# Gate weights sent through main memory and applied to the finished hidden product, instead of being spread by TensorE and applied ahead of the value

## The edit

The gate weights are turned in one transpose for the four items of a group (64 rows of item and expert), copied to `combT`, written to a tensor in main memory, and read back by ten transfers per group. A transfer takes one expert of each of one or two tiles and repeats its row of 512 weights over 64 partitions. `weigh` moves behind `times_value` and multiplies the hidden product in place with these weights. `spread_comb`, the 0/1 matrix `pick`, the split of the weights into parts and `preset_comb` go. The bank of a piece is free once its activation has read it. The weights of tiles 0 and 1 have buffers of their own; those of tiles 2 to 7 lie over `pT`, which is free after the last item's attention. `rden` has two buffers; the attended items stay in one bank. The turned inputs of the first group use the bank `front` instead of `acc_ps`. The order lists of all engines are new (not shown in full).

```diff
+CW_READS = ((0, 1), (1, 2), (2, 4), (4, 6), (6, 8))
...
+            for g in range(NG):
+                sp.wait_ge(combT_ok, g + 1)
+                sp.dma_start(spread_d[g].rearrange("e n t -> n e t"), combT[:, g, :]).then_inc(cw_out[g], 16)
+                sp.wait_ge(cw_out[g], 16)
+                for i, (k0, k1) in enumerate(CW_READS):
+                    if g:
+                        sp.wait_ge(gw_ok, k1)
+                    elif k0 == CW_OWN:
+                        sp.wait_ge(pv_mm, NB)
+                    for e in range(2):
+                        rows = spread_d[g].rearrange("(k e) n t -> e k (n t)", e=2)[e:e + 1, k0:k1, :]
+                        sp.dma_start(cw_rows(e, k0, k1), rows.to_broadcast([HID, k1 - k0, FT])).then_inc(cw_in[g][i], 16)
...
-            def preset_comb(n):
-                pool.memset(combT[:, :, :].bitcast(F32), 0.0).then_inc(comb_set, 1)
-                pool.wait_ge(mask_in, 16)
-                pool.tensor_copy(pick.rearrange("p (e h) -> p e h", e=EXPERTS), mask_s[:, HEADS + 3 * QD:].unsqueeze(2).to_broadcast(
-                    [128, EXPERTS, HID])).then_inc(pick_ok, 1)
...
-            def weigh(q):
-                s = q % TBUF
-                dve.wait_ge(c_mm, among(q, ROUTED))
-                if q >= TBUF:
-                    dve.wait_ge(hv_ok, q - TBUF + 1)
-                dve.tensor_tensor(ga[:, s, :], (ga if q < SILU_FROM else th)[:, s, :], hin_bank(q), ALU.mult).then_inc(gw_ok, 1)
...
+            def weigh(q):
+                s = q % HBUF
+                dve.wait_ge(hv_ok, q + 1)
+                wait_weights(dve, q)
+                dve.tensor_tensor(hid[:, s, :], hid[:, s, :], cw(TILE_OF[q]), ALU.mult).then_inc(gw_ok, 1)
...
             def turn_comb(g):
-                pe.wait_ge(parts_ok, 2 * g + 2)
-                for i in range(GROUP):
-                    last = pe.transpose(misc(g)[0:2 * EXPERTS, TOK * i:TOK * i + TOK],
-                                        comb_parts[:, GROUP * g + i].rearrange("p a e -> p (a e)").bitcast(F32), ident_s[:, :])
-                last.then_inc(combT_mm, 1)
-
-            def spread_comb(q):
-
-                k = TILE_OF[q]
-                wait_activated(pe, q)
-                pe.wait_ge(combT_ok, q // HT + 1)
-                pe.wait_ge(pick_ok, 1)
-                pe.matmul(hin_bank(q), pick[:, 128 * k:128 * k + 128], combT[:, q // HT, :], start=True, stop=True).then_inc(c_mm, 1)
+                pe.wait_ge(comb_ok, g + 1)
+                if g == 0:
+                    pe.wait_ge(vz_ok, NB)
+                pe.transpose(comb_bank(g)[0:GROUP * EXPERTS, 0:TOK], comb[:, GROUP * g:GROUP * g + GROUP, :].rearrange("p n e -> p (n e)"),
+                             ident_s[:, :]).then_inc(combT_mm, 1)
...
                     if last is not None and done is hin_mm:
-                        wait_weighed(pe, last)
+                        wait_activated(pe, last)
```

The part of TensorE's list around the first group's weights, before and after:

```diff
-shifted:23 project_out:6 turn_comb:0 attend:7 hidden:1 project_out:7 down:0 turn_ffn:2 spread_comb:1
-hidden:2 turn_ffn:3 hidden:3 gate:1 spread_comb:2 hidden:4 down:1 spread_comb:3 hidden:5
+shifted:23 project_out:6 attend:7 hidden:1 turn_comb:0 project_out:7 down:0 turn_ffn:2 hidden:2
+hidden:3 hidden:4 turn_ffn:3 hidden:5 gate:1 down:1 hidden:6 down:2 hidden:7
```

## The computation

```python
x = x + attention(layernorm(x), ctx)          # 16 heads, then w_out and b_out
xf = layernorm(x)
g = sigmoid(xf @ gate_w.T)                    # 16 experts
topv, topi = top_k(g, 4)
combine = scatter(topv / sum(topv))           # 4 weights above zero per token
hin = einsum('td,edh->eth', xf, e_win)
vin = einsum('td,edh->eth', xf, e_vin)
h = silu(hin) * vin * combine.T[:, :, None]
routed = einsum('eth,ehd->td', h, e_wout)
shared = silu(xf @ ws_in) * (xf @ vs_in) @ ws_out
return x + shared + routed
```

## Baseline

| | |
|---|---|
| time, median of 3 | 111.11 us (111.04 to 111.33) |
| profiled execution | 111.17 us, span 109.1 us on the page |
| TensorE (PE) busy | 100.0 us, 92% of the span |
| VectorE (DVE) busy | 78.4 us, 72% |
| ScalarE (ACT) busy | 62.4 us, 57% |
| GpSimd (POOL) busy | 60.4 us, 55% |
| moved by DMA | 5.96 MB |

### Its profile

One profiled execution on the slowest core, in us unless ns is written; L12 is line 12 of the kernel. 1 busy time (PEld: TensorE's weight loads), 2 busy tenths in 40 slices (PEclk: granted clock), 3 DMA queues, 4 the chain that ended last, 5 costly groups with the idle time before them and its releaser, 6 DMA issues. The chain is left out here.

```text
span 109.1 us, 2616 instructions; the slowest of 8 cores (108.4 to 109.2 us)
## 1 busy us (share of the span) xinstructions
PE 100.0 (92%) x932; PEld 82.7 (76%) x932; DVE 78.4 (72%) x188; ACT 62.4 (57%) x123; POOL 60.4 (55%) x70
## 2 busy tenths in 40 slices
PE   6999599998899988999998979999989999999990
PEld 6999478787688867879877638778677888888870
DVE  5546998786998669697898852899991766979111
ACT  0434717976477688799586255965566283546020
POOL 5370742689999898795910477074748185404000
PEclk9999999999999999999999999999999999999999
DMA  2536028144187879000000000000000000030003
GB/s 63 108 80 119 6 73 190 51 121 87 33 173 194 195 170 293 18 0 6 0 0 6 0 3 0 0 0 0 0 6 0 0 0 0 0 96 0 0 0 96
DMA packets 7844, 5.96 MB, mean 55 GB/s; under 512 B 1073, under 2 KB 7065, under 8 KB 7833
## 3 DMA queue, kind: packets, MB, share of 16 engines
q1 hardware_dynamic: 7236, 5.47, 20.1%
q10 hardware_dynamic: 597, 0.35, 1.7%
HBM read 3.08 MB, written 0.52 MB: 33 GB/s over the span
## 5 line engine op out<-in xcount | busy, mean ns | idle before, releaser
L467 POOL TENSOR_TENSOR hid_lo<-hid,hid_hi 128x512 fp32r<-128x512 f32 x14 | 18.1, 1303 | 21.6 <-ACT hid_hi L592 21.6
L333 POOL TENSOR_TENSOR kz<-qk_in,mask_s 112x1232 fp32r<-112x1232 f32 x7 | 15.7, 2261 | 4.6 <-DMA qk_in<-qk_part 4.6
L539 ACT ACTIVATE pT<-exp_ps 128x512 f32<-128x512 f32 (+1 forms) x24 | 13.4, 593 | 3.9 <-PE exp_ps L884 3.9
L669 DVE TENSOR_REDUCE mx<-score_ps 128x8 f32<-128x616 f32 x16 | 12.8, 798 | 1.9 <-PE score_ps L863 1.3
L592 ACT CAST hid_hi<-hid 128x512 fp32r<-128x512 f32 x16 | 9.9, 620 | 6.6 <-DVE hid L750 4.1
L884 PE MATMUL exp_ps<-qk_in,kz 112*128 112x128 f32 (+1 forms) x96 | 12.4, 265 | 0.0
L884 PEld LDWEIGHTS exp_ps<-qk_in,kz 112*128 112x128 f32 (+1 forms) x96 | 10.4, 169 | 2.2 <-issue 1.2
L675 DVE RECIPROCAL rden<-pv_ps 128x128 f32<-128x128 f32 x8 | 7.6, 954 | 4.4 <-PE pv_ps L899 4.4
L863 PE MATMUL score_ps<-kz,qk_in 96*128 96x308 f32 x32 | 8.3, 340 | 2.6 <-DVE qk_in L635 1.5
L779 PE MATMUL score_ps<-warm_s 128*128 128x128 f32 x34 | 7.5, 396 | 1.0 <-POOL warm_s L409 1.0
L779 PEld LDWEIGHTS score_ps<-warm_s 128*128 128x128 f32 x34 | 6.8, 298 | 1.1 <-POOL warm_s L409 1.0
(11 more groups left out here) (177 smaller groups left out, 261.5 us busy)
## 6 DMA issues: line engine op xcount, KB each, us to landing
qk_in<-qk_part SPq DMA_DIRECT2D x9, 128.0 KB, 3.3
qk_in<-qk_part SPq DMA_DIRECT2D x9, 77.0 KB, 2.9
win_f<-in_win SPq DMA_DIRECT2D x2, 288.0 KB, 4.3
vin_f<-in_vin SPq DMA_DIRECT2D x2, 288.0 KB, 5.7
wout_f<-in_wout SPq DMA_DIRECT2D x2, 288.0 KB, 6.0
x_s<-in_x SPq DMA_DIRECT2D x2, 128.0 KB, 2.7
x_s<-in_x SPq DMA_DIRECT2D x1, 256.0 KB, 4.5
out<-win_f SPq DMA_DIRECT2D x1, 256.0 KB, 2.3
```

The lines of the kernel that those rows point to most:

```text
L333: return eng.tensor_tensor(kz[:, n % 4, :, :].rearrange("p u (l k) -> p u l k", l=QUART), qk_in[:, j, :, 2 * TOK + KEYS * i:2 * TOK + KEYS ...
L467: pool.tensor_tensor(hid_lo[:, s, :], hid[:, s, :], hid_hi[:, s, :].bitcast(F32), ALU.subtract).then_inc(pool_lo_ok, 1)
L539: act.activation(pT[rows, n % 2, 4 * c:4 * c + 4, :], exp_bank(i)[rows, :].rearrange("p (t q) -> p t q", t=4), ACT.Exp, scale=SCALE).then_ ...
L669: dve.tensor_reduce(mx[:, n, 8 * h:8 * h + 8].rearrange("p (u l) -> p u l", u=2), score_ps.rearrange("p (u c) -> p u c", u=2)[:, :, 0:QUAR ...
```

## A guess before measuring

TensorE was taken to set the pace in the feed-forward part. From 111.1 us, about 6 us leaving TensorE and 2 us added for a stall gave 107.1; the prediction was 107.0 us, range 104.8 to 109.6.

## Measured

The kernel now needs 1.0% more time.

The kernel with the change takes 112.3 us (median of 20 runs) against 111.09 us for the kernel before, a ratio of 1.0102 (95% interval 1.008 to 1.0124): 1% slower, where 107.0 us was forecast. Some executions of any kernel run disturbed on one die, at a lower clock and for longer; they count in the medians and not in the ratios, so the two can differ a little.

The account below looks back on a forecast made before the run.

Parts of the forecast that it names:

- The new orders count as 0, give or take 1 us: Attention part: its new order lists were counted as changing the time by 0, give or take 1 us.
- VectorE's work is about the same: Feed-forward part: VectorE's work was taken as about the same after the change, with no time added for it.
- Together about 6 us: Feed-forward part: 16 spreading products (3.5 to 5.0 us), fewer turning transposes (about 1) and a 0.78 us wait leave TensorE.
- The stall for late weights: First group's weights, turned later and sent through main memory, reach TensorE late: 1 to 2 us, once.
- the second group's weights have slack: Feed-forward part, second group: its gate weights were said to have slack, so no stall was counted for them.
- Slow reads: Rival: repeated weight reads arrive late, TensorE waits 0.8 us or more per first-group tile, about 112.5 us; slower given 0.10.

## Review

### Why the prediction was wrong

The change was forecast to bring the kernel from 111.1 to 107.0 us, and it takes 112.3 us. The main cause is that taking the spreading off TensorE is paid for twice elsewhere. The new order lists, which hide the trip of the gate weights through main memory, cost 3.2 us, and the weighing, which now reads both its inputs from SBUF and collides there with GpSimd, costs 1.8 us. Without either the new mechanism takes 107.25 us (ratio 0.9656): a run with the order lists of the kernel before, no transfers of weights, and an operation with one input in place of the weighing. With the new lists in place of the old ones that run took 110.47 us (0.9944), and with a multiplication of two inputs from SBUF in the operation's place 112.49 us (1.0106). Together that is 5.0 us, and 107.3 + 5.0 = 112.3 us.

The forecast was a sum: 111.1, less about 6 for what leaves TensorE, plus up to 2 for a stall, nothing for the rest. Term by term:

- **"The new orders count as 0, give or take 1 us"** is the step that failed by most: 3.2 us. It looked at what the new lists say of the attention part, and not at what they do behind it. Of the 3.2 us, 2.4 lie behind the first hidden piece, on every core. There the new list has the turn of the second group's gate weights one hidden piece earlier, and TensorE waits for them there, 0.8 us in the run with one input and no trip and 1.72 us in the kernel after, and it waits for other engines besides. With the old lists that run shows no wait of TensorE from 70 to 100 us. But this wait is only a part: with no weighing and no transfers it is gone, and the new lists still took 109.12 us, 1.9 us more than the old ones with the one-input operation. Which of the moved stages costs how much was not taken apart and stays open.
- **"VectorE's work is about the same"** failed too: 1.8 us. The operation has the same number of elements, but before it read one input from PSUM, and now both come from SBUF. With a one-input operation of the same length in its place, and all waits and transfers kept, the kernel took 110.72 us instead of 112.3. With only the second input moved from PSUM to SBUF the kernel before became 1.3 us slower (112.41 us). In the timeline an instance takes 0.69 us alone and 1.6 to 1.8 us when it starts behind a low part of GpSimd; the 16 took 17.4 us instead of about 11. The Trainium skill, page "SBUF — State Buffer", section "Who interferes with whom", says that a VectorE instruction with two inputs in SBUF contends with a GpSimd instruction that reads SBUF, as its second input comes through the interface that both share. The traces agree: 0.69 against 1.74 us with two inputs, and 0.668 to 0.686 us for all 16 instances with one input.
- **"Together about 6 us"** for what leaves TensorE was too much; 3.8 us came (111.1 to 107.25, give or take 0.6). The 16 spreading products were counted with 3.5 to 5.0 us, by the distance between starts in the timeline, and with these products left out of the kernel before it took 107.52 us, 3.5 us less. The fewer turning products and the wait of 0.78 us that goes were added at about their full length. They did go, but together with the new place of the weighing, behind the value, they brought a few tenths of a us.
- **The stall for late weights** was put at 1 to 2 us once. The chain was read well: the first weighed piece was expected to be ready for TensorE near 70.5 us and was at 70.8, VectorE waits 2.4 us for the first group's weights, and TensorE 0.6 us for that piece. But in the time of the kernel as it is the trip costs nothing that shows (ratio 1.0102 with it, 1.0106 without). This is bought by the orders. With the orders of before it costs 4.1 us (113.74 us), as VectorE stands 3.68 us ahead of the second group's first weighing. That the second group's weights have slack, as the prediction said, is true only with the new lists.
- **Slow reads**, the way in which the time was to end at 112.5 us, did not happen: the transfers of 256 KB landed in a median of 6.2 us, several in flight, at up to 249 GB/s in a slice of the page. That 112.5 us is close to the measured time is luck, as the cause was another. The sum behind it doesn't come out either: eight tiles at 0.8 us are 6.4 us, which added to 107.1 gives 113.5.

What each of these is worth depends on the others. In the old orders the collision costs 2.4 us and the trip 4.1 us; in the new ones 1.8 and nothing. With collision and trip both in the kernel, the new lists are 1.6 us better than the old ones (112.3 against 113.74 us). So they are the better of the two lists for this mechanism, and the mechanism is a bad trade with either: with the new ones, 5.0 us paid for 3.8 us.

### What to carry to other kernels

Ask of each operand where it lies before you call an engine's work unchanged: moving one input of a VectorE operation from PSUM to SBUF, in a stretch where GpSimd works on SBUF, can more than double an instance, and the profile shows that as duration and not as waiting. Price a removal and what replaces it apart: take the removed work out alone (3.5 us here) and you know what the replacement may cost. When a change brings new order lists, run them without the change's other parts: here that alone showed 3.2 us. An order that hides a latency can pay for it elsewhere.

### What the runs showed of the hardware

- The blocked time is inside VectorE's instruction: 1.74 us with an idle time before it that ends on a DMA, and no wait of the weighing on GpSimd in any row. GpSimd's side is longer too: its low part has a mean of 1390 ns after and 1303 ns before, and the longest took 1749 ns after and 1367 ns before.
- The collision is not of this operation alone, nor of two inputs alone, and the kernel before has it too. When it starts behind a low part of GpSimd, the copy of 16 columns of `topw`, which has one input, took 1.30 us before and 1.20 us after, against 0.11 us alone. The product of 64 columns that makes `comb` took 1.20 us before and 1.17 us after, against 0.23 us alone. The maximum with one input showed nothing of this in 16 instances.
- The clock is a part of what the slowest cores pay, and not of the collision as such. Six of eight cores after had a mean clock of 0.984 or 0.985, that is, a fall to the 1.2 GHz level once. On four of them it was low for some 3 us between 70 and 78 us, in a stretch where TensorE also pauses, and from the first hidden piece to the end they took 53.6 to 54.0 us, like the two with the full clock there (53.6 us). On the other two it was low between 79 and 84 us, with TensorE busy throughout while it was low, and they took 54.9 and 55.1 us. Without the transfers it was the same: 53.6 to 53.7 us on six cores, and 54.8 to 54.9 on the two whose clock fell there. With the one-input operation in place of the weighing, and the transfers kept, seven of eight cores took 52.2 to 52.5 us. So the collision costs some 1.3 us at the full clock, and the fall of the clock 1.2 us or more on the cores that it hits.
